# Six layers of local attention: norms in quarters of the partitions, masks added on VectorE, shifts in one transfer

## The edit

The sums of squares become four products with 32 output rows each: row group 2k + half holds operand k (Q or K), tokens of one half, so the logarithm and the exponential cover half as many columns. The spread becomes four transfers of 32 source rows, each copied four times. The mask is no longer accumulated into the scores by a product with a bf16 identity; VectorE adds it while it moves the scores from PSUM to SBUF, and maxima and subtraction then work in SBUF. The next unit's scores wait for that move. PSUM's score bank is cleared once at the start, the identity is gone. In the first attention the stacked queries are ordered group by group, the 17 tiles of maxima run across the borders of heads in pieces of 128, 64 or 32 rows, and the shifts of a group go in one transfer instead of five.

```diff
-CONSTS = 2 * P + LANE_B + 3 * KB + 1
+SUM_ROWS = P // 4
+CONSTS = 2 * P + SUM_ROWS + 3 * KB + 1
-MAXIMA = GROUP * FULL + 1
+MAXIMA = GROUP * W // P
+FIRST_ORDER = (0, 5, 9, 13, 1, 6, 10, 14, 2, 7, 11, 15, 3, 8, 12, 16, 4)
+def tile_pieces(t):
+    pieces, row = [], 0
+    while row < P:
+        i, q = divmod(t * P + row, W)
+        rows = next(n for n in (P, P // 2, P // 4) if row % n == 0 and row + n <= P and q + n <= W)
+        pieces.append((i, q, row, rows))
+        row += rows
+    return pieces
...
-                for i in range(GROUP):
-                    sp.dma_start(shift[:, g, i, 0:FULL * P], negmt[FULL * i:FULL * (i + 1), :]).then_inc(m_in, 16)
-                sp.dma_start(shift[:, g, :, FULL * P:W], negmt[GROUP * FULL:MAXIMA, :]).then_inc(m_in, 16)
+                sp.dma_start(qs[SHIFT_ROW:SHIFT_ROW + 1, g * GROUP * W:(g + 1) * GROUP * W], negmt[:, :]).then_inc(m_in, 16)
...
             def spread(u):
-                n = TN[chunk(u)]
+                n = TN[chunk(u)] // 2
...
                 for k in range(2):
-                    both = rinvc[HALF * k:HALF * (k + 1), u % 2, 0:n].rearrange("p (o n) -> p o n", o=1).broadcast_to([HALF, 2, n])
-                    sp.dma_start(rinv[:, u % 2, k, 0:n], both).then_inc(rinv_in[u % 2], 16)
+                    for half in range(2):
+                        rows = slice(SUM_ROWS * (2 * k + half), SUM_ROWS * (2 * k + half + 1))
+                        copies = rinvc[rows, u % 2, 0:n].rearrange("p (o n) -> p o n", o=1).broadcast_to([SUM_ROWS, 4, n])
+                        sp.dma_start(rinv[:, u % 2, k, half * n:(half + 1) * n], copies).then_inc(rinv_in[u % 2], 16)
...
+            dve.wait_ge(mask_ready, 1)
+            dve.wait_ge(*first_over)
+            nc.vector.memset(pscore[:, :], 0.0).then_inc(score_cleared, 1)
...
+            def take_score(u):
+                ...
+                dve.wait_ge(scored, u + 1)
+                if u >= 2:
+                    dve.wait_ge(turned, u - 1)
+                nc.vector.tensor_tensor(prob_view(u), score_view(u), mask[:, strip, begin:begin + COLUMNS[f], :], ALU.add).then_inc(score_taken, 1)
+
             def column_maxima(u):
-                dve.wait_ge(scored, u + 1)
-                nc.vector.tensor_reduce(negm[:, u % 2, some], score_view(u), axis=AX.X, op=ALU.max, negate=True).then_inc(max_ready, 1)
+                dve.wait_ge(score_taken, u + 1)
+                nc.vector.tensor_reduce(negm[:, u % 2, some], prob_view(u), axis=AX.X, op=ALU.max, negate=True).then_inc(max_ready, 1)
 
             def below_maximum(u):
                 dve.wait_ge(max_ready, u + 1)
-                nc.vector.tensor_tensor(prob_view(u), score_view(u), by_column(negm, u), ALU.add).then_inc(below_ready, 1)
+                nc.vector.tensor_tensor(prob_view(u), prob_view(u), by_column(negm, u), ALU.add).then_inc(below_ready, 1)
...
             def logarithm(u):
-                n = TN[chunk(u)]
+                n = TN[chunk(u)] // 2
...
             def invert(u):
-                n = TN[chunk(u)]
+                n = TN[chunk(u)] // 2
...
             def sum_squares(u):
-                n = TN[chunk(u)]
+                n = TN[chunk(u)] // 2
                 for k in range(2):
-                    last = nc.tensor.matmul(pk[LANE_B * k:LANE_B * (k + 1), 0:n], headsum, sq[:, k, 0:n], ...)
+                    for half in range(2):
+                        rows = slice(SUM_ROWS * (2 * k + half), SUM_ROWS * (2 * k + half + 1))
+                        last = nc.tensor.matmul(pk[rows, 0:n], headsum, sq[:, k, half * n:(half + 1) * n], ...)
...
             def score(u):
                 pe.wait_ge(qk_ready, u + 1)
-                pe.wait_ge(dve_init, 1)
                 if u:
-                    pe.wait_ge(below_ready, u)
-                nc.tensor.matmul(pscore[:, 0:columns * KB], identb[:, :], mask[:, strip, begin:begin + columns, :]...,
-                                 start=True, stop=False, skip_group_check=True)
+                    pe.wait_ge(score_taken, u)
+                else:
+                    pe.wait_ge(score_cleared, 1)
...
-                                                qkn[rows, k_slot(u), at - WIN:at + QB], start=False, stop=True, skip_group_check=True)
+                                                qkn[rows, k_slot(u), at - WIN:at + QB], start=True, stop=True, skip_group_check=True)
```

More of the change, by code:

```diff
@@ L224, in first_attention @@
         NDMA_STACK = 16 * 2 * len(TERMS_Q)
-        NDMA_SHIFT = 16 * (GROUP + 1)
+        NDMA_SHIFT = 16
         GUARD = MAXIMA * KC
@@ L274, in part_to_stacks @@
                             src = part_scr[side, part, :, 0:n].rearrange("(h r) n -> r h n", r=DA)
-                            sp.dma_start(rows[:, heads, :], src[:, heads, :]).then_inc(stacks_in[which], 16)
+                            place = slice(which * GROUP, (which + 1) * GROUP) if side == 0 else heads
+                            sp.dma_start(rows[:, place, :], src[:, heads, :]).then_inc(stacks_in[which], 16)
             group_heads = lambda g: slice(g, HA, NG)
@@ L286, in sync @@
                 part_to_stacks(part, 1, group_heads(1))
-            shift = qs[SHIFT_ROW:SHIFT_ROW + 1, :].rearrange("a (i g n) -> a g i n", g=NG, n=W)
             for g in range(NG):
                 sp.wait_ge(m_ready, g + 1)
-                for i in range(GROUP):
-                    sp.dma_start(shift[:, g, i, 0:FULL * P], negmt[FULL * i:FULL * (i + 1), :]).then_inc(m_in, 16)
-                sp.dma_start(shift[:, g, :, FULL * P:W], negmt[GROUP * FULL:MAXIMA, :]).then_inc(m_in, 16)
+                sp.dma_start(qs[SHIFT_ROW:SHIFT_ROW + 1, g * GROUP * W:(g + 1) * GROUP * W], negmt[:, :]).then_inc(m_in, 16)
                 if g == 0:
@@ L368, in vector @@
                 dve.wait_ge(first_filled, t + 1)
-                at = t if t == MAXIMA - 1 else t % GROUP * FULL + t // GROUP
+                at = FIRST_ORDER[t]
                 ins = nc.vector.tensor_reduce(negm[:, at:at + 1], first_tile(t)[:, :], axis=AX.X, op=ALU.max, negate=True)
@@ L470, in g_step @@
                     t, c = i // KC, i % KC
-                    for hd in range(GROUP) if t == MAXIMA - 1 else (t // FULL,):
+                    for hd, q, row, n_rows in tile_pieces(t):
+                        at = (g * GROUP + hd) * W + q
                         h = head(g, hd)
-                        rows, q0 = (slice(hd * OWN, (hd + 1) * OWN), FULL * P) if t == MAXIMA - 1 else (slice(0, P), t % FULL * P)
-                        last = nc.tensor.matmul(gbank(n)[rows, :], qs[0:SHIFT_ROW, h * W + q0:h * W + q0 + rows.stop - rows.start],
+                        last = nc.tensor.matmul(gbank(n)[row:row + n_rows, :], qs[0:SHIFT_ROW, at:at + n_rows],
                                                 ks[0:SHIFT_ROW, h * S + c * BANK:h * S + (c + 1) * BANK], start=True, stop=True,
@@ L491, in score @@
                 h = head(g, hd)
+                at = (g * GROUP + hd) * W
                 dst = score_tile(n)
@@ L494, in score @@
                     last = nc.tensor.matmul(dst[:, c * BANK:c * BANK + CHA], ks[:, h * S + kt * P:h * S + (kt + 1) * P],
-                                            qs[:, h * W + c * CHA:h * W + (c + 1) * CHA], start=True, stop=True)
+                                            qs[:, at + c * CHA:at + (c + 1) * CHA], start=True, stop=True)
                 last.then_inc(scored, 1)
@@ L539, in first_maxima @@
                     pe.wait_ge(first_used, t - GROUP + 1)
-                for i in range(GROUP) if t == MAXIMA - 1 else (t % GROUP,):
+                for i, q, row, n_rows in tile_pieces(FIRST_ORDER[t]):
                     of_head = slice(i * LANE, i * LANE + DA)
-                    rows, q0 = (slice(i * OWN, (i + 1) * OWN), FULL * P) if t == MAXIMA - 1 else (slice(0, P), t // GROUP * P)
-                    last = nc.tensor.matmul(first_tile(t)[rows, c * BANK:(c + 1) * BANK], rest[of_head, 0, q0:q0 + rows.stop - rows.start],
+                    last = nc.tensor.matmul(first_tile(t)[row:row + n_rows, c * BANK:(c + 1) * BANK], rest[of_head, 0, q:q + n_rows],
                                             rest[of_head, 1, c * BANK:(c + 1) * BANK], start=True, stop=True, skip_group_check=True)
@@ L599, in prologue_buffers @@
     sb = lambda n, s, d=F32: ctx.enter_context(nc.sbuf_tensor(n, s, d))
-    mask, identb, epsc = sb("mask", [P, 2, STRIP, KB], BF16), sb("identb", [P, P], BF16), sb("epsc", [P, 3])
+    mask, epsc = sb("mask", [P, 2, STRIP, KB], BF16), sb("epsc", [P, 3])
     wqk = [sb(f"wqk_{n}", [P, NP, 2 * P], F32R) for n in ("high", "low")]
@@ L607, in prologue_buffers @@
     xa, xb = sb("xa", [P, 2, SLOTS + 1]), sb("xb", [P, SLOTS + 1])
-    return mask, identb, epsc, wqk, wv, xs, xa, xb
+    return mask, epsc, wqk, wv, xs, xa, xb
 def layers(nc, sem, first, prologue, early_free, first_over, w_qk, w_v, w_o, w_1, w_2, xnt, oa, den_scr, inv_scr, out):
-    mask, identb, epsc, wqk, wv, xs, xa, xb = prologue
```

(61 more changed lines are left out.)

## The computation

```python
x = L0_attn_x                                   # (4, 1024, 128) f32
xn = _layernorm(x)
x = x + first_attention(xn) + layers(xn)        # 16 heads of 8, full softmax, masked after it; six layers

def attn_layer(x, Wqkv, qs, ksc, Wo):           # 16 heads of 64
    q, k, v = heads(x @ Wqkv)
    q, k = l2norm(q) * qs, l2norm(k) * ksc      # t / max(norm(t), 1e-12)
    q = q * cos * scale + rotate_half(q) * sin * scale
    k = k * cos * inv + rotate_half(k) * sin * inv
    sim = einsum(q, k) * 8                      # blocks of 32 queries x 64 keys (own and former block)
    sim = where(mask, -max, sim)
    return softmax(sim) @ v @ Wo
def ffn_layer(x, g, bln, W1, b1, W2, b2): ...   # layernorm, a * gelu(gate), W2
# six times: x = attn_layer(shift_tokens(x)) + x; x = ffn_layer(shift_tokens(x)) + x
```

## Baseline

| what | value |
|---|---|
| median of 3 runs | 829.54 us (826.83 to 839.14) |
| profiled execution, time | 833.43 us |
| profiled execution, span of its slowest core | 831.9 us |
| spans of the 8 cores | 819.6 to 831.9 us |
| granted clock of the 8 cores | 0.941 to 0.953 |
| PE / DVE / ACT / POOL busy | 731.2 / 583.0 / 567.1 / 371.2 us |
| chain that ended last | PE 68%, issue 7%, DVE 7%, ACT 6%, DMA 5%, POOL 4%, SPq 3% |
| L1295, sums of squares, 384 instructions | 73.1 us busy |
| L1149, logarithm on ScalarE, 96 | 50.1 us busy, 522 ns each |
| L985, maxima on VectorE, 96 | 46.0 us busy, 479 ns each |
| DMA queue q1 | 90,504 packets, 101.69 MB, 43.9% |

### One profiled run, no edit

One profiled execution on the slowest core, in us unless ns is written; L12 is line 12 of the kernel. 1 busy time (PEld: TensorE's weight loads), 2 busy tenths in 40 slices (PEclk: granted clock), 3 DMA queues, 4 the chain that ended last, 5 costly groups with the idle time before them and its releaser, 6 DMA issues.

```text
span 831.9 us, 30514 instructions; the slowest of 8 cores (819.6 to 831.9 us)
## 1 busy us (share of the span) xinstructions
PE 731.2 (88%) x10528; PEld 457.1 (55%) x10528; DVE 583.0 (70%) x975; ACT 567.1 (68%) x1149; POOL 371.2 (45%) x333
## 2 busy tenths in 40 slices
PE   4779898888998998989989999899989987899974
PEld 3424333345565665756656666666656665566652
DVE  4657667507987887778878877668777785567732
ACT  3304565787788787887878868688687785568723
POOL 9503123253575544555436445364453544334430
PEclk9657999999999999999999999899999998799986
DMA  3237100017565464655546546365454754335410
GB/s 101 67 65 193 56 2 2 13 30 219 173 189 153 135 186 136 189 155 132 173 130 189 156 124 171 104 188 158 130 154 113 211 138 124 93 83 168 132 34 14
DMA packets 90653, 103.64 MB, mean 125 GB/s; under 512 B 10884, under 2 KB 80516, under 8 KB 90244
## 3 DMA queue, kind: packets, MB, share of 16 engines
q1 hardware_dynamic: 90504, 101.69, 43.9%
HBM read 24.06 MB, written 1.55 MB: 31 GB/s over the span
## 4 chain that ended last, share of the span: by engine, by line
PE 68%; issue 7%; DVE 7%; ACT 6%; DMA 5%; POOL 4%; SPq 3%; DVEq 0%; ACTq 0%; POOLq 0%
PE pqk L1265 10%; PE pattn L1344 7%; PE pscore L1316 7%; PE py L1355 7%; PE pqk L1295 6%; PE a_pacc L529 4%; DMA rinv<-rinvc 4%; PE pattn L1329 3%; PE a_pG L474 3%; PE a_pS L494 3%; PE pqk L1363 2%; PE px L1363 2%; PE px L1400 2%; DVE a_halfmax L379 2%; PE px L1379 2%
## 5 line engine op out<-in xcount | busy, mean ns | idle before, releaser
L886 POOL TENSOR_TENSOR prob<-prob,rec 128x320 f32<-128x320 f32 (+2 forms) x96 | 103.2, 1074 | 296.5 <-DVE rec L1003 296.5
L882 POOL TENSOR_TENSOR rot<-rot,swp 128x640 f32<-128x640 f32 (+5 forms) x96 | 145.8, 1519 | 17.6 <-DVE swp L967 17.6
L967 DVE TENSOR_TENSOR rot<-raw,table 128x640 f32<-128x640 f32 (+5 forms) x96 | 104.4, 1087 | 26.1 <-ACT raw L1141 26.1
L442 ACT ACTIVATE a_work<-a_pS 128x544 f32<-128x544 f32 x118 | 67.6, 624 | 66.7 <-PE a_pS L494 66.6
L978 DVE SCALAR_TENSOR_TENSOR qkn<-rinv,rot 128x640 f32<-128x640 f32 (+5 forms) x96 | 86.3, 899 | 31.2 <-DMA rinv<-rinvc 28.5
L1149 ACT ACTIVATE lnss<-pqk,epsc 128x320 f32<-128x320 f32 (+5 forms) x96 | 50.1, 522 | 82.1 <-PE pqk L1295 81.3
L985 DVE TENSOR_REDUCE negm<-pscore 128x5 f32<-128x320 f32 (+2 forms) x96 | 46.0, 479 | 66.6 <-PE pscore L1316 65.8
L1265 PE MATMUL pqk<-x_high,wqk_high 128*128 128x320 f32 (+5 forms) x192 | 78.7, 410 | 14.7 <-DVE x_low L919 11.8
L379 DVE TENSOR_REDUCE a_halfmax<-a_pG 128x1 f32<-128x512 f32 x102 | 68.3, 690 | 27.1 <-PE a_pG L474 26.5
L967 DVE TENSOR_TENSOR swp<-swp,table 128x640 f32<-128x640 f32 (+5 forms) x96 | 79.0, 823 | 8.0 <-DMA swp<-raw 7.5
L1355 PE MATMUL py<-ot,wo 128*128 128x320 f32 (+4 forms) x192 | 78.6, 493 | 1.6 <-ACT ot L1175 1.6
(11 more groups left out here) (159 smaller groups left out, 1607.4 us busy)
## 6 DMA issues: line engine op xcount, KB each, us to landing
swp<-raw SPq DMA_DIRECT2D x112, 160.0 KB, 2.3
rinv<-rinvc SPq DMA_DIRECT2D x112, 160.0 KB, 2.9
vb<-va SPq DMA_DIRECT2D x52, 192.0 KB, 2.9
raw_w<-in_w_qk SPq DMA_DIRECT2D x48, 128.0 KB, 2.5
vb<-va SPq DMA_DIRECT2D x32, 128.0 KB, 2.4
raw_w<-in_w_v SPq DMA_DIRECT2D x24, 128.0 KB, 2.4
wo<-in_w_oB SPq DMA_DIRECT2D x24, 128.0 KB, 2.9
swp<-raw SPq DMA_DIRECT2D x16, 192.0 KB, 2.9
```

Source lines behind the costliest of these rows:

```text
L442: nc.scalar.activation(prob[:, n % NPROB, :].rearrange("p (c n) -> p c n", c=C), chunks(score_tile(n)), ACT.Exp, scale=SCALE_A).then_inc(e ...
L882: nc.gpsimd.tensor_tensor(rot[:, u % 2, :, 0:n], rot[:, u % 2, :, 0:n], swp[:, u % 2, :, 0:n], ALU.add).then_inc(rotated, 1)
L886: nc.gpsimd.tensor_tensor(prob_view(u), prob_view(u), by_column(rec, u), ALU.mult).then_inc(prob_ready, 1)
L967: nc.vector.tensor_tensor(dst[:, u % 2, :, 0:n], src[:, u % 2, :, 0:n], table[:, which:4:2, lo:hi], ALU.mult).then_inc(done, 1)
```

## Forecast, written ahead of the run

TensorE was taken to bound the layers until VectorE fills. Its saving of 0.53 us a unit, 51 us over 96 units, was counted at a quarter, 12 us, the first attention at about nothing: likeliest 818 us, range 797 to 845.

## Measured

The kernel now needs 9.1% more time.

The kernel after the change takes 902.66 us (median of 4 runs, 900.71 to 906.67) against 834.34 us (median of 4, 826.83 to 844.86) for the kernel before on the same chip. The ratio is 1.0905, 95% interval 1.083 to 1.098: slower by 9%. A few executions in which one die ran at a lower clock are left out of all ratios here, though not of the medians, so a ratio can differ from that of the medians beside it.

The account below looks back on a forecast made before the run.

Parts of the forecast that it names:

- TensorE sets the pace, so that time off it counts until VectorE is full: Six layers, 205 to 790 us: TensorE busy 186 of 200 us, VectorE and ScalarE 160; savings count until VectorE fills.
- the likely case: Whole kernel: likeliest 818 us, with 12 us gained in the layers and about nothing in the first attention.
- The saving on the sums of squares: Layers, TensorE: four 32-row products side by side save 0.32 of 0.64 us a unit.
- ScalarE's logarithm and exponential: Layers: over half the columns, from 0.52 us each, some 0.35 us a unit goes, partly ahead of next K projection.
- The four transfers, kept for the unlikely side: Layers' norms: the last of four queued transfers lands 1.2 us later, against 0.67 us gained ahead; strongest way to slower.
- the whole unlikely case: Layers: late norms put VectorE and scores 0.5 us later in most units; with the new pass 850 us.
- VectorE takes one more pass, 0.47 us: Layers: another pass over the scores, 0.47 us, plus a second short wait; 45 us or more in all.
- VectorE's slack: Layers: VectorE waits 0.74 us a unit for scores; faster TensorE and the new pass take 0.5 each, leaving none.
- a quarter of TensorE's saving: Layers: of 51 us saved on TensorE over 96 units, a quarter, 12 us, counted as gain.
- the 0.21 us a unit for the mask product: Layers, TensorE: without the mask product, the first score product starts 0.21 us earlier per unit.
- The first attention comes out at nothing, with 22 pieces for 20: First attention: 22 row pieces for 20 and four transfers fewer a group; about nothing in time.

## Afterwards

### Why the prediction was wrong

The kernel was forecast at 818 us and took 902.66, slower by 9% (ratio 1.083 to 1.098). Its main cause, the largest of three by what was measured, is the number of DMA issues: the norms of a unit (the spread of each head's norms over the 128 rows) go in four transfers instead of two, and each issue holds SyncE's queue for 0.6 us in the median, for 80 KB as for 160 KB. Four transfers put into the kernel before, with all else left, cost 3.5% (2.0 to 5.1) by themselves; the whole part on the norms costs 4.4% (2.9 to 6.0), the masks on VectorE 2.3% (1.2 to 3.5), the first attention's new tiles 2.2% (1.1 to 3.2), and the three parts, norms, masks and first attention, multiply to 1.0916. The intervals of the three overlap, so their order is less sure than that each of them costs.

Point by point:

- **TensorE sets the pace, so that time off it counts until VectorE is full.** True before the change (68% of the chain of waits ran through TensorE), but VectorE was the only other limit that the likely case allowed for. After it TensorE has 47% of the chain and SyncE's queue 19%. The saving on the sums of squares is there, though smaller than the 0.32 us a unit that was counted (73.1 to 50.0 us busy, 0.24 a unit), and none of it can be seen in the time: the norms' part alone made the kernel slower. ScalarE's logarithm and exponential were said to last mostly by their length and to give 0.35 us a unit; on half the columns they went from 522 to 391 ns and from 548 to 413 ns, 0.27 us together.
- **The four transfers, kept for the unlikely side.** This is the step that failed most. They were priced as latency alone: the last of four lands 1.2 us later, less 0.67 us gained ahead of it. But the queue is also a resource, and its other issues were put at nothing: in a slot at 505 us those of norms, swap, V and weights took 3.6 us of 5.3 before; after, in a slot at 503 us, they take 5.5 us and, with steps of some 0.1 us between them, all of 6.0 us. Two more issues of 0.6 us and those steps already add up to 5.3 us with the 3.6, so this sum would have shown a full slot. Over many slots the pauses would have held the new issues (59.5 us of waits from 450 to 650 us, of which four transfers alone left 17.7), but not in each slot. How the cost divides between the later landing and the full queue wasn't separated. Even the whole unlikely case, 850 us, was too low; it had no slower subtraction, and the first attention at nothing.
- **VectorE takes one more pass, 0.47 us.** The pass took 477 ns. Missed was that the subtraction behind it changed its source from PSUM to SBUF: with two SBUF operands it went from 467 to 709 ns in the mean from 250 to 750 us, up to 1.67 us beside GpSimd. With the mask added in place in PSUM the masks' part costs 0.46% (0.23 to 0.69) instead of 2.3%. That VectorE's slack was small, 0.74 us a unit, was right. But a quarter of TensorE's saving was still counted as gain, and of the 0.21 us a unit for the mask product nothing came through, even with the subtraction as fast as before.
- **The first attention comes out at nothing, with 22 pieces for 20.** Wrong by 14.8 us. The count of pieces was right and said nothing, because what counts is which of them run side by side. Before, the last tile of a group's maxima had four 32-row pieces of four heads, which overlapped: 16 instructions in 3.64 us. After, it straddles two heads in pieces of 32, 32 and 64 rows; the two of 32 overlapped, the one of 64 ran by itself behind them, and 12 instructions took 7.55 us. This tile accounts for 3.9 us of the 14.1 by which the maxima end later, and the four tiles ahead of it for the rest. In both traces instructions that use different numbers of the array's columns never overlapped by more than 0.07 us, and those of one number often did, so each change from 128 columns to 64 or 32 and back cost an overlap. That is read from the two traces; no run kept the pieces and changed only their order. From 29 us to the end of the maxima TensorE's granted clock is 0.50, the 1.2 GHz level, in both kernels, after a wait of over 5 us; an instruction lasts 1.06 us there, for 0.59 us ahead of that wait, so a lost overlap is dear.
- **The clock.** Not spoken of in the forecast. Its granted level for TensorE from 250 to 450 us is 0.92, for 1.00 before, and 0.98 with four transfers alone. The same products last longer with it, the first of each K or Q projection 452 ns in the mean for 410. The traces show the lower clock together with more waits of TensorE for its operands; that the waits are its cause was not tested, and its share in the 9% wasn't separated.

What stays open: whether the shorter products and activations would pay with two transfers. That needs the two halves of the norms in one transfer, and wasn't tried. Issuing two of the four from ScalarE is no way out: 11.3% slower than before the change (10.8 to 11.9), where ScalarE stood still for some 1.2 us a unit and TensorE's waits for ScalarE's copies of the outputs went from 1.6 to 42.8 us.

### What to carry to other kernels

Treat the issuing queue as an engine: before splitting a transfer, add up the queue's issues in one slot, with the steps between them, and compare the sum with the slot; half the bytes were no cheaper to issue here. Before a VectorE pass moves from PSUM to SBUF, look at what GpSimd does beside it; with two SBUF operands the pass took twice its time here wherever GpSimd was at work as it began (1,053 ns for 465). And count products on parts of the array by which of them overlap, not by how many there are.

### What the runs showed of the hardware

- One DMA issue from SyncE took 0.6 us in the median, for 80 KB as for 160 KB (603 and 582 ns), single ones up to 2.7 us, and the one transfer of 17 rows of 256 bytes that carries a group's shifts took 0.56 to 0.75 us. ScalarE's own issues took 612 ns in the median, and in the trace it computed nothing during any of its 192. The Trainium skill's page "DMA: Bandwidth & Descriptors", section "Rules for kernel authors", says that spreading transfers over the engines doesn't help bandwidth and only saves issue time of the sequencer. The runs agree that it takes the time off SyncE, and show the other side: with two of the four norm transfers issued by ScalarE the kernel took 1.1134 times the time before, against 1.0905 with all four on SyncE.
- Cutting the norms' transfers into more and smaller packets (118,064 for 90,504, same bytes) didn't load the DMA engines more: 39.3% of the span for 43.9%, in a span 9% longer, about 356 us for 365.
- Four sums of squares on 32 output rows and half the columns run side by side: they were 50.0 us busy in 96 units, where two on 64 rows and all columns were 73.1 us. The saving is a third and not a half.
- With two operands in SBUF, a VectorE subtraction of 128 x 256 to 128 x 384 took 1,053 ns in the mean if a GpSimd instruction was running as it began (47 cases, up to 1,668 ns), and 465 ns if none was (48 cases). With one operand in PSUM it was 492 and 456 ns.
- Products of 8 rows on 128, 64 and 32 columns of the array, each next to the other: those of one number of columns overlapped, those of different numbers by 0.07 us at most, also where their rows of the array and their PSUM banks were different.
